# Eight-head attention: two-axis sums and maxima on VectorE, value masking on ScalarE, GpSimd's keys after VectorE's

## The edit

- The maximum and the sum of each head over both halves are each one `tensor_reduce` over two axes, in place of a reduction over one axis and a `tensor_tensor` that joins the halves.
- The masking of the values moves from VectorE to ScalarE: three strided copies from PSUM, scaled per partition by a column of the mask, into buffers that GpSimd has cleared once in `prepare`.
- GpSimd starts its key expansions only when VectorE has finished those of the first pair.

```diff
                 self.p = [c(P, 2, NH3 + 1, SEQ) for _ in range(2)]
-                self.peak2, self.total2 = ([c(P, 2, NH3) for _ in range(AHEAD)] for _ in range(2))
                 self.peak, self.total, self.inverse = ([c(P, NH3) for _ in range(AHEAD)] for _ in range(3))
                 self.vw = [c(G3, 2, 3, 3, KF) for _ in range(2)]
+                self.vw_heads = [x.rearrange("p i v g n -> p (i v g n)").rearrange("p (q s d) -> p q s d", q=6, s=24) for x in self.vw]
...
                     ch.step(nc.gpsimd.memset(self.p[b][:, :, NH3, :], 0.0))
+                    ch.step(nc.gpsimd.memset(self.vw[b], 0.0))
...
                 pool.wait_ge(qk.sem, qk.done(0))
+                pool.wait_ge(first_keys["L3"], 1)
                 for img in range(2):
                     expand(1, img)
...
-                    ch.step(nc.vector.tensor_reduce(self.peak2[b], psum, AX_X, ALU.max))
-                    ch.settle()
-                    ch.step(nc.vector.tensor_tensor(self.peak[b], self.peak2[b][:, 0], self.peak2[b][:, 1], ALU.max))
+                    ch.step(nc.vector.tensor_reduce(self.peak[b], psum.rearrange("p k h t -> p h k t"), AX_XY, ALU.max))
                     ch.settle()
...
-                    ch.step(nc.vector.tensor_reduce(self.total2[b], self.s[b], AX_X, ALU.add))
-                    ch.settle()
-                    ch.step(nc.vector.tensor_tensor(self.total[b], self.total2[b][:, 0], self.total2[b][:, 1], ALU.add))
+                    ch.step(nc.vector.tensor_reduce(self.total[b], self.s[b].rearrange("p k h t -> p h k t"), AX_XY, ALU.add))
                     ch.settle()
                     nc.vector.reciprocal(self.inverse[b], self.total[b]).then_inc(summed.sem, 1)
...
-                def value(u, b):
-                    dve.wait_ge(v_sum.sem, v_sum.done(u))
-                    dve.wait_ge(mixed.sem, mixed.done(3 * u - 4))
-                    for img in range(2):
-                        shape = [G3, 3, 3, KF]
-                        last = nc.vector.tensor_tensor(self.vw[b][:, img],
-                                                       bank[0:G3, 6, img * DIM:(img + 1) * DIM].rearrange("p (v n) -> p v n", v=3).unsqueeze(2).broadcast_to(shape),
-                                                       const("vmask8").rearrange("p (g n) -> p g n", g=3).unsqueeze(1).broadcast_to(shape), ALU.mult)
-                    last.then_inc(v_in.sem, 1)
...
                     part1(3 * u + 1, 1)
-                    value(u, 0)
...
-                        if j == 1 and p + 1 < PAIRS:
-                            value(u + p + 1, (p + 1) % 2)
...
+                def value(u, b):
+                    act.wait_ge(v_sum.sem, v_sum.done(u))
+                    act.wait_ge(mixed.sem, mixed.done(3 * u - 4))
+                    for c in range(3):
+                        last = nc.scalar.activation(self.vw_heads[b][:, :, c::11], bank[0:G3, 6, 0:2 * DIM].rearrange("p (q s d) -> p q s d", q=6, s=NH3)[:, :, c::3],
+                                                    ACT.Copy, scale=const("vmask8")[:, c * HD3:c * HD3 + 1])
+                    last.then_inc(v_in.sem, 1)
...
                 def group(g):
                     u, units = g * PAIRS, 3 * PAIRS
+                    value(u, 0)
                     exp(3 * u + 2, 2)
...
                         if n + 3 < units:
                             exp(w + 3, n + 3)
+                        if n % 3 == 1 and n + 2 < units:
+                            value(u + n // 3 + 1, (n // 3 + 1) % 2)
```

More of the change, by code:

```diff
@@ L1382, in act @@
             def act(self, act):
-                copied, v_sum = cnt("tokens_copied", self.g0), cnt("v_sum", self.u0)
+                copied, v_sum, v_in = cnt("tokens_copied", self.g0), cnt("v_sum", self.u0), cnt("v_in", self.u0)
                 shifted, exped, turned, p_in = (cnt(n, self.w0) for n in ("shifted", "exped", "turned_probs", "probs_in"))
```

## The program it belongs to

```python
q3, q4, q5 = (q[..., :g], q[..., g:2 * g], q[..., 2 * g:])   # g = 8; k and v likewise
def _attn(q, k, v, scale):
    a = jax.nn.softmax(jnp.einsum('bhqd,bhkd->bhqk', q, k) * scale, axis=-1)
    return jnp.einsum('bhqk,bhkd->bhqd', a, v)
x3 = merge(_attn(q4, jnp.concatenate([k3, k4], axis=2), jnp.concatenate([v3, v4], axis=2), scale))
x4 = merge(_attn(q5, jnp.concatenate([k3, k5], axis=2), jnp.concatenate([v3, v5], axis=2), scale))
x5 = merge(_attn(q5, jnp.concatenate([k4, k5], axis=2), jnp.concatenate([v4, v5], axis=2), scale))
out = jnp.concatenate([x3, x4, x5], axis=2)
return out @ w_proj.T + b_proj
```

## Baseline

| | before |
|---|---|
| time, median of 3 runs | 661.57 us (659.63 to 662.33) |
| the profiled execution's own time | 659.3 us |
| its span, slowest core | 657.5 us |
| spans of the 8 cores | 649.0 to 657.5 us |
| mean granted clock of TensorE, 8 cores | 0.898 to 0.916 |
| TensorE, matmul busy | 538.0 us (82%) |
| VectorE busy | 472.8 us (72%) |
| ScalarE busy | 318.6 us (48%) |
| GpSimd busy | 116.3 us (18%) |

### Its profile

The page is one execution under the profiler, slowest core; times in us unless marked ns, Lnnn a source line. Parts: engine busy times, 40 slices in busy tenths (PEclk is TensorE's granted clock), DMA queues, the critical chain, the costliest instruction groups (busy, mean ns, idle before and its releaser), DMA issues.

```text
span 657.5 us, 9301 instructions; the slowest of 8 cores (649.0 to 657.5 us)
## 1 busy us (share of the span) xinstructions
PE 538.0 (82%) x3399; PEld 413.9 (63%) x3399; DVE 472.8 (72%) x872; ACT 318.6 (48%) x641; POOL 116.3 (18%) x144
## 2 busy tenths in 40 slices
PE   5544559957998999899756688997889989989996
PEld 2312358724567999755545544995467746679995
DVE  1469673866757998755699966576698466679985
ACT  1555654232256787356456411653233432677771
POOL 0000000020510000024277713000263214100000
PEclk9857568969999899995887689998999999999999
DMA  7999999999000444400000000585000000004200
GB/s 236 303 345 337 342 321 342 339 349 337 32 1 1 168 169 168 169 0 1 0 1 0 1 0 1 174 307 191 1 1 3 1 1 0 1 1 169 84 1 15
DMA packets 9391, 80.82 MB, mean 123 GB/s; under 512 B 1281, under 2 KB 1826, under 8 KB 2466
## 3 DMA queue, kind: packets, MB, share of 16 engines
q1 hardware_dynamic: 9346, 80.23, 35.8%
HBM read 80.00 MB, written 0.23 MB: 122 GB/s over the span
## 4 chain that ended last, share of the span: by engine, by line
PE 45%; DVE 16%; DMA 14%; issue 12%; POOL 7%; ACT 4%; SPq 1%; DVEq 1%; ACTq 0%; POOLq 0%; PEldq 0%; PEld 0%
DMA slot<-in_wte 14%; PE bank L1584 9%; PE bank L1618 9%; PE bank L303 5%; DVE arena L2439 3%; POOL arena L593 2%; POOL arena L1193 2%; PE bank L692 2%; PE bank L1861 2%; DVE wte_parts L486 1%; PE bank L1857 1%; PE bank L1872 1%; PE bank L368 1%; DVE arena L2421 1%; PE bank L669 1%
## 5 line engine op out<-in xcount | busy, mean ns | idle before, releaser
L303 PE MATMUL bank<-resident 128*128 128x512 bf16 (+1 forms) x405 | 105.8, 397 | 27.8 <-POOL rounded L2147 11.5
L303 PEld LDWEIGHTS bank<-resident 128*128 128x128 bf16 x405 | 38.0, 102 | 77.1 <-POOL rounded L2147 15.4
L1618 PE MATMUL bank<-split_mem 128*128 128x304 f32 x480 | 74.3, 304 | 6.4 <-DVE split_mem L1739 3.8
L1584 PE MATMUL bank<-split_mem 128*128 128x304 f32 x480 | 77.1, 310 | 1.0 <-ACT wide L1661 1.0
L1618 PEld LDWEIGHTS bank<-split_mem 128*128 128x128 f32 x480 | 69.3, 190 | 7.4 <-issue 4.3
L1584 PEld LDWEIGHTS bank<-split_mem 128*128 128x128 f32 x480 | 71.3, 194 | 1.8 <-ACT wide L1661 1.5
L465 ACT ACTIVATE slot<-slot 128x896 f32<-128x896 f32 x45 | 42.1, 940 | 15.6 <-DMA slot<-in_wte 14.1
L486 DVE TENSOR_REDUCE wte_parts<-slot 128x3 f32<-128x2688 f32 x12 | 35.2, 2950 | 17.3 <-DMA slot<-in_wte 17.1
L1739 DVE TENSOR_TENSOR split_mem<-wide,split_mem 128x608 fp32r<-128x608 f32 x48 | 37.9, 790 | 10.3 <-ACT split_mem L1650 9.7
L2161 POOL TENSOR_TENSOR arena<-arena 128x608 f32<-128x608 f32 x24 | 35.6, 1485 | 18.3 <-DVE arena L2421 13.0
L1728 DVE TENSOR_TENSOR wide<-wide,bank 128x608 f32<-128x608 f32 x48 | 37.4, 778 | 0.0
(11 more groups left out here) (371 smaller groups left out, 1163.5 us busy)
## 6 DMA issues: line engine op xcount, KB each, us to landing
slot<-in_wte SPq DMA_DIRECT2D x27, 1344.0 KB, 16.4
slot<-in_experts SPq DMA_DIRECT2D x24, 1344.0 KB, 7.0
late<-in_late SPq DMA_DIRECT2D x1, 3360.0 KB, 21.6
late<-in_wo SPq DMA_DIRECT2D x1, 1728.0 KB, 21.6
slot<-in_wte SPq DMA_DIRECT2D x3, 448.0 KB, 17.5
rest<-in_rest SPq DMA_DIRECT2D x1, 1281.0 KB, 17.8
arena<-in_patches SPq DMA_DIRECT2D x1, 912.0 KB
arena<-in_w_emb SPq DMA_DIRECT2D x1, 576.0 KB
```

The source lines that it names most:

```text
L303: nc.tensor.matmul(bank[:, b, first:], constants[:, 0:P], constants[:, first:], start=True, stop=True)
L1584: last = nc.tensor.matmul(bank[:, n % 4, 0:TOKENS], r32(w), r32(x), start=(i == 0), stop=(i == len(pairs) - 1))
L1618: last = nc.tensor.matmul(bank[:, y, 0:TOKENS], r32(w2[:, f, own:own + P]), r32(x), start=(e == 0 and f == 0 and i in (0, 3)), stop=(e == ...
```

## Measured

Faster: a run takes 0.66% less time than it did.

| | before | after |
|---|---|---|
| time, median of 7 runs each | 661.57 us (657.48 to 669.2) | 654.76 us (654.15 to 657.57) |
| profiled execution: its time, its span | 659.3, 657.5 us | 654.3, 652.5 us |
| VectorE busy | 472.8 us | 458.5 us |
| ScalarE busy | 318.6 us | 321.9 us |
| TensorE busy | 538.0 us (82%) | 542.1 us (83%) |

The ratio of after to before is 0.9934, with a 95% interval of 0.9906 to 0.9962. It compares fast runs alone and leaves out one slow run of the kernel before (669.2 us), so it says 2.5 to 6.2 us faster, 4.4 us at its middle, while the medians of all runs differ by 6.8 us.

A forecast was written before the change was run, and what follows sets the result against it. The prediction took VectorE to pace the eight-head attention's loop, with TensorE close behind and limiting it after the change. From 661.6 us it took 3.0 for the opening and 3.3 for the loop: 655.3 us, range 652.0 to 658.8.

The forecast's parts named there:

- The loop, forecast at 38.1 us: Eight-head attention, first to last transpose: 41.4 us before, TensorE alone needs 38.1, so 3.3 us more gained.
- VectorE's saving beyond TensorE's pace: Attention loop: about 14 us of VectorE's work goes; what exceeds the loop's 3.3 us is lost behind TensorE.
- the other three periods: Attention loop: TensorE alone needs about 2.9 us for one period and 5.3 for the last two, without scores.
- The opening, forecast 3 us earlier: Before the attention loop: earlier keys and less VectorE work bring the first transpose about 3 us earlier.
- the first keys "1.1 us earlier": Opening: with GpSimd's key expansion behind VectorE's, the keys come an estimated 1.1 us earlier.
- the 1.9 forecast: First scores to first transpose: small maxima, small sum and first masking (1.5 us) leave; then TensorE's warming limits.
- The larger clearing, forecast as free: GpSimd's larger clearing of buffers falls where GpSimd is idle, so it was given no cost.
- The reductions over two axes, forecast as dear as those over one: VectorE's maximum and sum in the attention: same cost as one-axis reductions, having as many elements.
- The way to a slower kernel: Attention: two-axis reductions jump between two banks and take twice as long, loop 2 us longer, about 663 us; slower 0.03.
- ScalarE's masking, forecast as one microsecond per pair off the path: Attention loop: ScalarE, idle for over half of it, masks values in small strided copies, one microsecond per pair.

## Afterwards

### Why the prediction was right

**The outcome and its main cause.** The forecast was 655.3 us (652.0 to 658.8), the time 654.76. The eight-head attention was paced by VectorE and is now paced by TensorE. Before, GpSimd's normalisation waited for VectorE's reciprocals at all twelve units (27.9 us), and TensorE in turn waited for GpSimd before six of its twelve transposes (4.6 us); after, TensorE waits before none, and the loop from the first to the last transpose fell from 41.4 to 37.85 us. Taking VectorE's masking away alone brought 3.0 us in the loop and 1.3 in the opening (the stretch from the projection to the first transpose), the two-axis reductions alone 2.2 and 0.6, while 8.8 us of extra work given back to VectorE after the change cost the loop 0.3 us.

**The loop, forecast at 38.1 us.** It was worked out from periods of TensorE that in the kernel before ended without a wait, 3.55 and 4.34 us; after, they are 3.50 and 4.33 on every core, and the other three periods, forecast at 2.9 and 5.3 us, took 2.87 and 5.15. That VectorE's saving beyond TensorE's pace would be lost was right: VectorE's busy time fell by 14.3 us, the loop by 3.5. Leaving the warming matmuls out of the loop shortened it by another 3.4 us, which is what a loop paced by TensorE does.

**The opening, forecast 3 us earlier.** It was 2.7. The step that was mis-sized is the first keys "1.1 us earlier". VectorE's two expansions took 1.49 us for 2.51, so the keys were ready 1.0 us earlier, but the first scores came only 0.8 us earlier: TensorE had waited 0.73 us for the keys before, and now goes from its twelve warming matmuls straight to the scores. Up to the first scores it is the warming that limits now, which the forecast expected only further on. The rest of the opening, from the first scores to the first transpose, went from 8.1 to 6.2 us, the 1.9 forecast. There TensorE's next warming matmuls ended at about 476.4 us, and so did GpSimd's first normalisation (475.18 + 1.21), so that neither alone is the limit. GpSimd's wait tested alone brought 0.8 us at the scores and at most 0.4 at the first transpose.

**The larger clearing, forecast as free.** This step was wrong, though small. GpSimd is idle there, but VectorE isn't: a small statistic of the layer normalisation ahead of the projection takes 0.49 us beside the clearing where it took 0.17, and it lies on the path. The stretch from GpSimd's first clearing to the projection is 5.0 to 5.1 us on the cores whose clock stayed high in it, where it was 4.7 to 4.8; the two-axis reductions alone, which leave the clearing out, have 4.7 to 4.8 too. First the kernel after, then the kernel before:

```profile
459.04 1.06 POOL L1172 MEMSET arena<- 114x1152 f32 x1
459.63 0.49 DVE L281 TENSOR_SCALAR deviation<-mean_var 128x3 f32<-128x3 f32 x1
```

```profile
457.81 0.17 DVE L281 TENSOR_SCALAR deviation<-mean_var 128x3 f32<-128x3 f32 x1
```

The instruction ends when the clearing does. Not every small operation is held up: beside the second clearing, from 460.16 to 461.21 us, VectorE's reciprocal, its `tensor_tensor` and its two three-operand steps of the same 3 elements kept their 0.16 to 0.18 us. The Trainium skill, "SBUF — State Buffer", section "SBUF: two separate sides", has VectorE and GpSimd share one pair of ports that an instruction holds to its end, and names `tensor_scalar` among the operations that can take it; the row agrees.

**The reductions over two axes, forecast as dear as those over one.** They took 772 and 788 ns for 771 and 762. The way to a slower kernel, a doubled cost, did not occur.

**ScalarE's masking, forecast as one microsecond per pair off the path.** It is three copies of 340 to 368 ns, 1.07 us of busy time (0.86 us from end to end of a pair), and TensorE waits for none of it.

**What the prediction did not see.** TensorE's granted clock falls on some cores, and in other places after the change than before. In the traced execution before, it fell to 0.50, the lower of its two levels, on six of eight cores within 2 us after the first transpose. Three of them stayed there for 10 us and took 44.9 to 45.0 us for the loop, one took 43.4, two 42.0 to 42.1, and the two cores without such a fall 41.8. After, no core's clock fell between the projection and the last transpose, nor did one fall in the loop with the masking moved alone or the two-axis reductions alone; with GpSimd's wait alone it fell there on two cores. After the change it fell elsewhere: on three cores before the projection (that stretch then took 5.7 to 7.0 us for 5.1; before, one core fell there) and on the other five some 7 us behind the last transpose. The slowest core of before was not among the six, so the shorter loops of those don't carry the difference between the slowest cores of the two traces. The stage of a core with a high clock accounts for 2.7 + 3.5 - 0.3 = 5.9 us, inside the measured 2.5 to 6.2. What remains open is how much of each part arrives in the time: masking alone and the change with more work for VectorE measured 652.35 and 652.62 us in the same comparison, though their stages differ by some 1.6 us, and four runs each can't tell that apart.

### What to carry to other kernels

Before taking work from the engine that paces a loop, look for periods of the next engine that already run without a wait. Their length is what the loop can't get below by that means, and here it gave the loop within 0.3 us. Gains of parts that relieve the same engine overlap (2.2 and 3.0 us made 3.6), while a part may show little when tried alone if something that only another part removes gives its gain back (0.8 us at the first scores, 0.4 at the first transpose). Work moved to an idle engine is not always free: a clearing on idle GpSimd held up VectorE by 0.3 us. And work that must itself wait costs its engine more than its own duration: with VectorE's small joins gone, the masking of 1.42 us first stood 1.36 us in front of the next sum.

### What the runs showed of the hardware

- VectorE and GpSimd take turns when both multiply from SBUF to SBUF: VectorE's two expansions took 1.49 us alone and 2.51 beside GpSimd's, GpSimd's 2.39 and 3.50. Of VectorE's two, the one that started first took 0.79 us and the other 1.80. A `tensor_tensor` of 8 elements per partition took 0.17 us, and 0.57 to 0.61 beside GpSimd, while beside GpSimd's next expansion a sum over 608 elements took 0.77 us and the subtraction with one input in PSUM 0.79, as they did without it (0.78 and 0.79). The section "SBUF: two separate sides" of the Trainium skill's "SBUF — State Buffer" has a VectorE instruction with two SBUF inputs contend with a GpSimd instruction that reads SBUF; the rows agree.
- TensorE's granted clock can fall in a stretch in which it only has short waits. In the kernel before, core 1 ran at full clock until about 469.7 us, with TensorE busy 3.03 of 5 us from 465 us and no wait of it longer than 2.0 us, and then had 0.50, the lower of the two levels (1.2 of 2.4 GHz), for 10 us. The same work in the same execution left core 0 at 1.00, so the work alone doesn't decide it. The columns are stretch, length, busy us and count of TensorE, its weight loads, VectorE, ScalarE, GpSimd, then clock, DMA share, GB/s:

```profile
465.00:470.00 5.00, 3.03 (x22) 1.37 (x20) 4.83 (x10) 1.12 (x3) 2.38 (x2) 0.97 0.00 0
470.00:475.00 5.00, 5.00 (x22) 3.80 (x22) 4.45 (x9) 2.07 (x3) 2.38 (x2) 0.50 0.00 0
475.00:480.00 5.00, 5.00 (x39) 4.48 (x35) 3.44 (x8) 0.71 (x1) 2.41 (x2) 0.51 0.01 3
```

The same core after the change, over its opening and the start of its loop:

```profile
473.00:478.00 5.00, 4.94 (x37) 2.40 (x35) 4.39 (x8) 3.23 (x7) 2.78 (x3) 1.00 0.00 0
478.00:483.00 5.00, 5.00 (x53) 4.24 (x54) 4.57 (x7) 2.05 (x4) 3.19 (x3) 1.00 0.00 0
```
